# One maximum over two PSUM banks in place of two half maxima, with one semaphore wait

## The edit

Both matmuls of a query tile are now issued behind one wait, for the maximum of the tile before; only the second one signals `ms_full`. VectorE waits once and reduces all 1024 columns in one instruction, straight into `mcol` in the rounded type. The tile `mhalf`, the joining instruction and the semaphore `mcol_ok` go; the DMA waits for the last of the four maxima of its head.

```diff
@@ the DMA of the row, on SyncE
-                sp.wait_ge(mcol_ok, b * HEADS + h + 1)
+                sp.wait_ge(mx_done, (b * HEADS + h + 1) * TT)
@@ row_max, on VectorE
                 n = (b * HEADS + h) * TT + t
-                for half in range(KH):
-                    dve.wait_ge(ms_full, KH * n + half + 1)
-                    nc.vector.reduce_max(mhalf[:, h % 2, half, t:t + 1], psMS[:, 512 * half:512 * half + 512], AX.X
-                                         ).then_inc(mx_done, 1)
-                if t == TT - 1:
-                    dve.wait_ge(mx_done, KH * n + KH)
+                dve.wait_ge(ms_full, n + 1)
+                if t == 0:
                     need(dve, m_row[h % 2], 16 * (b * PAIRS + h // 2))
-                    nc.vector.tensor_tensor(mcol[:, h % 2, :], mhalf[:, h % 2, 0, :], mhalf[:, h % 2, 1, :], ALU.max
-                                            ).then_inc(mcol_ok, 1)
+                nc.vector.reduce_max(mcol[:, h % 2, t:t + 1], psMS[:], AX.X).then_inc(mx_done, 1)
@@ max_scores, on TensorE
+                need(pe, mx_done, n)
                 for half in range(KH):
-                    need(pe, mx_done, KH * n + half - 1)
                     cols = slice(512 * half, 512 * half + 512)
-                    nc.tensor.matmul(psMS[:, cols], q2[p % 2][e][:, 0, t::TT], k2[p % 2][e][:, 0, cols],
-                                     start=True, stop=True).then_inc(ms_full, 1)
+                    last = nc.tensor.matmul(psMS[:, cols], q2[p % 2][e][:, 0, t::TT], k2[p % 2][e][:, 0, cols],
+                                            start=True, stop=True)
+                last.then_inc(ms_full, 1)
```

More of the change, by code:

```diff
@@ L129, in flamingo_layer @@
         k2 = [[sb_a(f"k2_{i}{e}", [P, 2, NC], F32R) for e in range(2)] for i in range(2)]
-        mhalf = sb_a("mhalf", [P, 2, KH, TT])
         mcol = sb_a("mcol", [P, 2, TT], F32R)
@@ L220, in flamingo_layer @@
         s_full, exp_done, pv_done = sem("s_full"), sem("exp_done"), sem("pv_done")
-        ms_full, mx_done, mcol_ok = sem("ms_full"), sem("mx_done"), sem("mcol_ok")
+        ms_full, mx_done = sem("ms_full"), sem("mx_done")
         m_row = [sem(f"m_row{e}") for e in range(2)]
@@ L1148, in _ @@
             element(BATCH - 1, False, True)
-            pe.wait_ge(mx_done, KH * BATCH * HEADS * TT)
+            pe.wait_ge(mx_done, BATCH * HEADS * TT)
             tokens_in(0, 0)
```

## The program it belongs to

```python
B, NQ, D = 8, 512, 256          # queries
NC, DC = 1024, 192              # context rows
HEADS, DH = 8, 64
q = (layernorm(x) @ Wq).reshape(B, NQ, HEADS, DH)
k = (context @ Wk).reshape(B, NC, HEADS, DH)
v = (context @ Wv).reshape(B, NC, HEADS, DH)
sim = einsum('bihd,bjhd->bhij', q, k) * DH ** -0.5
attn = softmax(sim, axis=-1)
x = x + tanh(g_xattn) * (einsum('bhij,bjhd->bihd', attn, v) @ Wo + bo)
# then: top-2 of 8 experts plus a shared feed-forward layer
x = x + tanh(g_ffn) * moe(layernorm(x))
```

## Where the time went without the edit

| | before |
|---|---|
| median of 3 runs | 1751.71 us (1747.48 to 1753.35) |
| the profiled execution | 1752.06 us, span 1750.5 us |
| mean granted TensorE clock | 0.963 |
| TensorE matmuls (PE) | 1630.7 us busy, 93% |
| TensorE weight loads (PEld) | 1094.8 us, 63% |
| VectorE (DVE) | 864.2 us, 49% |
| ScalarE (ACT) | 737.6 us, 42% |
| the half maxima, 512 of them | 329.9 us, 686 ns each |
| the matmuls into psMS, 512 of them | 271.2 us, 602 ns each |

### Its profile

The page is one execution under the profiler, slowest core; times in us unless marked ns, Lnnn a source line. Parts: engine busy times, 40 slices in busy tenths (PEclk is TensorE's granted clock), DMA queues, the critical chain, the costliest instruction groups (busy, mean ns, idle before and its releaser), DMA issues. The chain is left out here.

```text
span 1750.5 us, 22565 instructions
## 1 busy us (share of the span) xinstructions
PE 1630.7 (93%) x5784; PEld 1094.8 (63%) x5785; DVE 864.2 (49%) x1759; ACT 737.6 (42%) x1222; POOL 222.9 (13%) x251
## 2 busy tenths in 40 slices
PE   2899999999999999999999999988787999999986
PEld 1565666666666666666566666656665677677664
DVE  3466466466457646746646645634444222222244
ACT  2456546545556546545654654531111222222211
POOL 3000000010000000000000001014443000000186
PEclk9899999999999999999999999987777999999999
DMA  5000000000000000000000000004224121221144
GB/s 171 1 13 13 1 13 13 0 12 12 0 12 0 12 0 12 12 0 12 12 0 12 12 1 1 1 21 148 96 96 153 57 64 63 65 63 63 57 143 136
DMA packets 58836, 68.88 MB, mean 39 GB/s; under 512 B 15529, under 2 KB 49458, under 8 KB 58674
## 3 DMA queue, kind: packets, MB, share of 16 engines
q1 hardware_dynamic: 51378, 50.49, 9.5%
q0 software_dynamic: 6144, 16.79, 2.9%
q10 hardware_dynamic: 1280, 1.19, 0.3%
HBM read 44.19 MB, written 24.12 MB: 39 GB/s over the span
## 5 line engine op out<-in xcount | busy, mean ns | idle before, releaser
L1099 PE MATMUL bank<-probs,v 128*128 128x512 f32 x1024 | 521.8, 591 | 0.0
L522 ACT ACTIVATE probs<-bank 128x512 f32<-128x512 f32 x512 | 296.9, 597 | 331.7 <-PE bank L1088 325.8
L692 DVE TENSOR_REDUCE mhalf<-psMS 128x1 f32<-128x512 f32 x512 | 329.9, 686 | 139.8 <-PE psMS L1056 136.0
L1056 PE MATMUL psMS<-k,q 128*128 128x512 f32 x512 | 271.2, 602 | 4.4 <-DVE mhalf L692 2.1
L1087 PE MATMUL bank<-q,k 128*128 128x512 f32 x512 | 263.9, 516 | 7.5 <-ACT probs L522 1.4
L1056 PEld LDWEIGHTS psMS<-k,q 128*128 128x128 f32 x512 | 157.8, 308 | 124.2 <-DVE mhalf L692 60.7
L1099 PEld LDWEIGHTS bank<-probs,v 128*128 128x128 f32 x1024 | 192.4, 188 | 44.6 <-issue 1.0
L1088 PE MATMUL bank<-q,k 128*128 128x512 f32 x512 | 201.6, 394 | 0.0
L390 POOL TENSOR_TENSOR oT<-oT,rden 128x512 f32<-128x512 f32 x32 | 40.7, 1273 | 1061.9 <-DVE rden L707 1061.9
L1087 PEld LDWEIGHTS bank<-q,k 128*128 128x128 f32 x512 | 97.0, 190 | 95.2 <-ACT probs L522 51.6
L681 DVE TENSOR_TENSOR k<-bank,k 64x512 fp32r<-64x512 f32 x128 | 88.1, 688 | 135.0 <-ACT k L491 135.0
(11 more groups left out here) (173 smaller groups left out, 1787.9 us busy)
## 6 DMA issues: line engine op xcount, KB each, us to landing
xs<-slots_dram SPq DMA_DIRECT2D x72, 128.0 KB, 2.0
results_dram<-ys SPq DMA_DIRECT2D x72, 128.0 KB, 1.7
xnb<-in_ctxT SPq DMA_DIRECT2D x8, 512.0 KB, 3.5
xnb<-in_ctxT SPq DMA_DIRECT2D x16, 256.0 KB, 3.6
w<-in_w1T SPq DMA_DIRECT2D x8, 512.0 KB, 3.5
w<-in_w2T SPq DMA_DIRECT2D x8, 512.0 KB, 4.7
out<-acc SPq DMA_DIRECT2D x8, 512.0 KB, 3.3
acc<-in_x SPq DMA_DIRECT2D x1, 3584.0 KB, 14.8
```

The costliest lines, as they stand in the source:

```text
L522: nc.scalar.activation(probs[:, s % NP, :], psS[s % 2][:], ACT.Exp, scale=SCALE).then_inc(exp_done, 1)
L692: nc.vector.reduce_max(mhalf[:, h % 2, half, t:t + 1], psMS[:, 512 * half:512 * half + 512], AX.X).then_inc(mx_done, 1)
L1056: nc.tensor.matmul(psMS[:, cols], q2[p % 2][e][:, 0, t::TT], k2[p % 2][e][:, 0, cols], start=True, stop=True).then_inc(ms_full, 1)
L1099: nc.tensor.matmul(psO[h % 2][:], v_and_ones, probs[:, s % NP, :], start=(c == 0), stop=(c == CC - 1)).then_inc(pv_done, 1)
```

## A guess before measuring

The prediction took TensorE to bound the attention. 159 gaps x 0.58 us is 92 us, less some 8 us, plus 7 us at the start: about 90 us slower, 1842 us, 8 times in 10 between 1808 and 1862.

## On the chip

Slower: a run takes 3.5% more time than it did.

The changed kernel took 1812.39 us (median of 4 runs, 1810.7 to 1813.77), the kernel before, run beside it, 1751.78 us: a ratio of 1.035, 95% interval 1.0329 to 1.037, or 60.6 us slower. The profiled executions have spans of 1809.1 and 1750.5 us, at the same mean granted clock of 0.963.

What follows compares the result with a forecast made beforehand.

Steps and rivals of the forecast that it cites:

- VectorE's saving is worth nothing, as it lies off the path: VectorE in the attention: one instruction over 1024 columns, about 1.22 us against 1.29, and the dropped joins gain nothing; TensorE bounds.
- the step grows because the maximum starts later and both banks come free later: Plain step: VectorE starts 0.23 us later, after the second matmul; next weights load at 653.92 instead of 653.33.
- a plain step grows by 0.58 us: Steps without further TensorE work behind the maxima: period of 1.78 us grows by about 0.58 us, TensorE idle meanwhile.
- 159 gaps are hit: Gaps without output products, transposes or value products behind the maxima: 20 in an element, 159 in all, 92 us at 0.58 each.
- 8 us for the first gap of each window: First gap of each window: some 8 us taken off the 92 us, as that gap was late before.
- the start adds 7 us: Eight tiles following each other at the start: period goes from 1.47 us to some 2.4 us, adding 7 us.
- the removed wait between the two matmuls might win time instead: Rival: second weights load earlier, other matmuls cover the chain; 256 steps gain 0.05 us each, 1740 us; chance of faster 0.04.

## Looking back

### Why the prediction was right, but for the size of the step

**The main cause.** The kernel became 60.6 us slower because the two PSUM banks stopped being a double buffer. Before, TensorE wrote one bank while VectorE read the other. After, both matmuls, the whole maximum and the release form one chain of 2.17 us, in a step in which TensorE has 1.79 us of work of its own. The forecast was 90 us of loss by this mechanism, half again too much: 1812 us lies only 4 us above the lower end of the stated range. Four kernels show the mechanism. With only the single wait for both banks put into the kernel before, it took 1791.4 us against 1748.78; with only the single signal behind both matmuls, 1779.65 us; with both and still two half maxima, 1821.26 us; and the changed kernel whose maximum reads just 512 columns, so that the chain is shorter than TensorE's work, took 1740.78 us.

**That VectorE's saving is worth nothing, as it lies off the path**: held against the kernel before. VectorE was busy 836.7 us instead of 864.2, and the kernel became slower. Inside the changed kernel, though, VectorE is on the path: with the same common wait and signal, but half maxima and their join, the loss was 72.5 us instead of 60.6, each against the kernel before run beside it. The price taken for 1024 columns, 1.22 us from another instruction of that width, was measured at 1.224 us. The Trainium skill, "VectorE: DVE Perf Modes", in the section on the TRN2 errata, has (N + 151) / 0.96 ns for an fp32 addition of N elements; worked out for 1024, that is an estimate of 1224 ns. The maximum out of PSUM took just that, 1224 ns.

**That the step grows because the maximum starts later and both banks come free later**: held, in both halves: +42.6 us for the common wait alone, +30.9 us for the common signal alone, 72.5 us for both. The Trainium skill, "PSUM — Partial Sum Buffer", in its summary of rules for kernel authors, advises to read PSUM in another bank than the one that a matmul is writing. All kernels here keep to that. In time, the alternation is this case's own number: with alternating banks a plain step is 1.79 us, and with both banks handed over together 2.17 us or more.

**That a plain step grows by 0.58 us**: this is the term that was mis-sized. It grew by 0.39 us, from 1.79 to 2.17. The prediction took the time from the weight load to VectorE's start out of an undisturbed step (0.86 us, and 0.23 for the second matmul, 1.09 us together) and carried it into a stalled one. In an undisturbed step that time holds about 0.2 us that belong to other work: the first weights are loaded while the value product before them runs, so that the second ones load only 0.43 us later (0.74 us for both, 0.31 for one). In a stalled step TensorE stands empty, the matmul follows its load at once, and the loads lie 0.21 us apart (in the trace after, at 672.73 and 672.94). VectorE then starts 0.89 us after the load, not 1.09. The kernel with the single wait alone shows the same on the first half: 0.66 us from a stalled load to VectorE's start, where a flowing step has 0.86. The Trainium skill, "TensorE: Matmul & The Clock Gate", section "Step-by-step: what each phase is for", describes such loads pulled ahead of matmuls in flight; the traces agree: in the kernel before, a step's first weights for the maxima load at 651.55, where the value product ahead of them starts at 651.54.

**That 159 gaps are hit (from one step's maximum matmuls to the next's, with no further TensorE work between), less 8 us for the first gap of each window**: near, by errors that cancel, which is luck. (The kernel has 161 such gaps: the first and the last element have fewer steps with further work.) 159 x 0.39 us less 8 us is 54 us; the trace has 56.1 us in the windows (60.2 in the gaps, less 4.1 between windows). Yet the 8 us were taken off in the wrong place: the first gaps grew by 0.53 us, more than the others, as the next load now waits for a whole maximum behind the reciprocals. It was the second gaps that grew less, by 0.26 us on average, as they were late before (mostly 1.95 us), and in the third window of an element two gaps that were late before (2.15 and 2.40 us) lost next to nothing (2.27 and 2.18 us).

**That the start adds 7 us**: held in size, 6.7 us, but partly by luck. The period was forecast at 2.4 us; it was 2.23 us for the first two tiles, at a granted clock of 1.00, and then 2.62 us, at 0.50. The forecast had no term for the clock.

**That the removed wait between the two matmuls might win time instead**: didn't happen. The second weights do follow sooner (0.21 us instead of 0.43), but only in steps that have already stalled for longer.

### What to carry to other kernels

Before two instructions on a consumer are joined into one, ask what their two ends released: a pair of buffers that alternate turns into a single buffer when they are filled, read and freed together, even if the joined instruction is the faster one. Compare the closed chain (fill, signal, read, signal) with the work that the producer has in one round; whatever it is longer, each round pays. And work out that chain from a round that has really stalled, since in a flowing one a weight load's time is partly the tail of the matmul before it.

### What the runs showed of the hardware

- A weight load followed by its matmul takes a different time by what runs ahead of it: the two loads of a tile start 0.43 us apart behind a running value product and 0.21 us apart behind an idle TensorE. A stall of 0.58 us by the chain's arithmetic thus cost only 0.39.
- The two signals of the chain are short: 0.05 us from the end of the maximum to the next weight load (0.12 in the first and the last element), and 0.19 us from where the score matmul takes over from the last maximum matmul (673.43) to VectorE's start (673.62).
- Rounding the output cost next to nothing on VectorE: 692 ns for 512 columns with a rounded output against 686 ns without. One maximum over two banks took 1224 ns, less than two half maxima back to back (1.29 us).
- At the start of the changed kernel the granted clock was 1.00 (2.4 GHz) from 46.6 to 51 us, with TensorE busy for 1.69 of these 4.40 us, and 0.50 (1.2 GHz) from 51.1 to 66; a tile of the same chain took 2.23 us at the first level and 2.62 at the second. Five periods at the lower level thus cost some 2 us by estimate, from these two lengths.
